# Softmax-attention block with two feed-forward halves: the probabilities in one piece of 512 columns a step

## What was changed

The loop issues all four pairs of a step and then the whole product for the step before, one matmul of 512 columns for each head (four instead of eight instructions a step). ScalarE's copy of the outputs stands behind the fourth exponential of a unit's first step in every unit, as it already did in the last. The inversion of the sums on VectorE is one step later.

```diff
--- before.py
+++ after.py
@@ -32,7 +32,7 @@
 KT = SEQ // P
 STEPS = KT
 LEAD = 3
-INVERT_STEP = 4
+INVERT_STEP = 5
 
 SQ = 32
 
@@ -585,7 +585,7 @@
                             act.wait_ge(pv_done, g - 1)
                         act.activation(probs[:, s % 2, h, :], score_banks[scores[u, s, k][0]], ACT.Exp,
                                        scale=SCALE_QK).then_inc(exp_done, 1)
-                        if u > 0 and (s, k) == ((0, 3) if u == LAST else (0, 1)):
+                        if u > 0 and (s, k) == (0, 3):
                             copy_o(u - 1)
 
 
@@ -973,33 +973,15 @@
                           start=True, stop=True).then_inc(s_ready, 1)
 
 
-            def pv(u, g, c, s, part):
-
-                if part == 0:
-                    pe.wait_ge(exp_done, GH * (STEPS * u + s + 1))
-                    if s == 0 and past(u):
-                        pe.wait_ge(o_copied, u)
-                cols = slice(part * UQ // 2, (part + 1) * UQ // 2)
+            def pv(u, s):
+                pe.wait_ge(exp_done, GH * (STEPS * u + s + 1))
+                if s == 0 and u > 0:
+                    pe.wait_ge(o_copied, u)
+                g = u // 2
                 for h in range(GH):
-                    mm = pe.matmul(ps_o[VW * h:VW * h + DH + 1, cols], v_all[:, g // BG * KT + s, g % BG * GH + h, :],
-                                   probs[:, s % 2, h, cols],
-                                   start=(s == 0 and part == 0), stop=(s == STEPS - 1 and part == 1))
-                if part == 1:
-                    mm.then_inc(pv_done, 1)
-
-            def pv_whole(u, s):
-                before = STEPS * u + s - 1
-                for part in range(2):
-                    pv(before // STEPS, before // STEPS // 2, None, before % STEPS, part)
-
-            def pv_behind(u, g, c, s, part):
-
-                if s > 0:
-                    pv(u, g, c, s - 1, part)
-                elif u == 0:
-                    fill(BLK // 2)
-                elif part == 0:
-                    pv_whole(u, s)
+                    mm = pe.matmul(ps_o[VW * h:VW * h + DH + 1, :], v_all[:, g // BG * KT + s, g % BG * GH + h, :],
+                                   probs[:, s % 2, h, :], start=(s == 0), stop=(s == STEPS - 1))
+                mm.then_inc(pv_done, 1)
 
 
             def last_qk(n):
@@ -1075,12 +1057,10 @@
                         for k, (j, kh) in enumerate(((0, 0), (0, 1), (1, 0), (1, 1))):
                             rows_max(j, kh)
                             scores_b(u, c, half, s, k)
-                            if k == 1 and (z is None or z == 0):
-                                pv_behind(u, g, c, s, 0)
-                        if z is None or z == 0:
-                            pv_behind(u, g, c, s, 1)
+                        if u == 0 and s == 0:
+                            fill(BLK)
                         else:
-                            pv_whole(u, s)
+                            pv((STEPS * u + s - 1) // STEPS, (s - 1) % STEPS)
                         for n, steps in enumerate(PROJ_STEPS):
                             for part in range(2):
                                 if steps[part] == z:
@@ -1090,8 +1070,7 @@
 
             for g in range(GROUPS):
                 group(g, g % NBUF)
-            for part in range(2):
-                pv(2 * GROUPS - 1, GROUPS - 1, 1, STEPS - 1, part)
+            pv(2 * GROUPS - 1, STEPS - 1)
 
 
             def second_hidden(n, c):
```

## The program it belongs to

```python
# x: (4, 1024, 128) f32; HEADS 16, DH 8, HIDDEN 384
x = x + 0.5 * ffn(layernorm(x))     # ffn: (silu(x wg^T) * (x wu^T)) wd^T, weights int8-valued / 127
x = x + attn(layernorm(x))
x = x + 0.5 * ffn(layernorm(x))

def attn(x):
    q, k, v = split(x @ qkv_w.T + qkv_b)                 # 16 heads of 8
    p = softmax(einsum('bhnd,bhmd->bhnm', q, k) / sqrt(8))
    return einsum('bhnm,bmhd->bnhd', p, v) @ out_w.T + out_b
```

## Baseline

| | before |
|---|---|
| median of the runs | 827.18 us (827.03 to 827.21) |
| the profiled execution, its time and its span | 827.3 us, 825.5 us |
| granted TensorE clock | full speed in all 40 slices |
| busy: TensorE matmuls, VectorE, ScalarE | 814.7, 720.9, 630.5 us |
| chain of waits, by engine | PE 92%, ACT 5%, DVE 1% |
| chain of waits, largest lines | L955 35%, L984 34% |
| VectorE's 512 reductions (L672) | 612.1 us busy, 17.0 us idle before them, 15.5 of it until L955 |
| ScalarE's exponentials (L586) | 672 of ps_b and 336 of ps_m, 598 ns each |

### One profiled run, no edit

How to read it: one execution, slowest core, us unless ns; L and a number is a source line. 1 busy time by engine, 2 the same in 40 slices (tenths; PEclk the granted TensorE clock), 3 DMA queues, 4 the chain that set the end, 5 groups by cost and what they waited for, 6 DMA issues and landing times.

```text
span 825.5 us, 17415 instructions
## 1 busy us (share of the span) xinstructions
PE 814.7 (99%) x7024; PEld 345.9 (42%) x7024; DVE 720.9 (87%) x888; ACT 630.5 (76%) x1156; POOL 104.1 (13%) x198
## 2 busy tenths in 40 slices
PE   7999999999999999999999999999999999999998
PEld 5665553333333333333333333333333333344666
DVE  4667789999999999999999999999999999955453
ACT  2342338998988898989988998999899888987231
POOL 4765420000000110000001100000011000003100
PEclk9999999999999999999999999999999999999999
DMA  5226231212212220202031302021312110001111
GB/s 155 71 68 215 93 136 56 52 43 52 46 37 56 69 72 25 66 16 67 15 81 44 82 15 67 19 63 32 79 50 73 43 40 15 16 28 44 41 39 39
DMA packets 29037, 47.95 MB, mean 58 GB/s; under 512 B 9613, under 2 KB 15757, under 8 KB 26909
## 3 DMA queue, kind: packets, MB, share of 16 engines
q1 hardware_dynamic: 28956, 46.84, 20.3%
HBM read 24.77 MB, written 21.76 MB: 56 GB/s over the span
## 4 chain that ended last, share of the span: by engine, by line
PE 92%; ACT 5%; DVE 1%; POOL 1%; DMA 1%; issue 0%; SPq 0%; DVEq 0%; POOLq 0%
PE ps_a L955 35%; PE ps_o L984 34%; PE ps_o L852 5%; PE ps_a L839 3%; PE ps_a L843 2%; PE ps_b L839 2%; ACT probs L586 2%; PE ps_b L843 2%; ACT o_sb L573 2%; PE ps_b L971 2%; PE ps_a L872 1%; PE ps_m L835 1%; PE ps_m L971 1%; PE ps_a L1051 1%; PE ps_o L877 1%; DMA wi<-wd_t 1%
## 5 line engine op out<-in xcount | busy, mean ns | idle before, releaser
L672 DVE TENSOR_REDUCE nmax<-ps_a 128x1 f32<-128x1024 f32 x512 | 612.1, 1220 | 17.0 <-PE ps_a L955 15.5
L586 ACT ACTIVATE probs<-ps_b 128x512 f32<-128x512 f32 x672 | 382.2, 598 | 41.2 <-PE ps_b L971 7.6
L955 PE MATMUL ps_a<-k_stack,q_stack 33*128 33x512 f32 x1024 | 364.7, 441 | 0.2 <-DVE hid L648 0.2
L984 PE MATMUL ps_o<-probs,v_all 128*9 128x256 f32 x4096 | 309.4, 381 | 0.6 <-ACT probs L586 0.6
L971 PE MATMUL ps_b<-q_stack,k_stack 35*128 35x512 f32 x672 | 270.4, 444 | 1.5
L955 PEld LDWEIGHTS ps_a<-k_stack,q_stack 33*128 33x128 f32 x1024 | 152.5, 184 | 211.4 <-DVE nmax L672 183.4
L586 ACT ACTIVATE probs<-ps_m 128x512 f32<-128x512 f32 x336 | 200.9, 598 | 19.5 <-PE ps_m L971 2.0
L971 PE MATMUL ps_m<-q_stack,k_stack 35*128 35x512 f32 x336 | 149.4, 445 | 0.8
L984 PEld LDWEIGHTS ps_o<-probs,v_all 128*9 128x9 f32 x4096 | 64.9, 88 | 179.0 <-ACT probs L586 90.6
L971 PEld LDWEIGHTS ps_b<-q_stack,k_stack 35*128 35x128 f32 x672 | 111.5, 184 | 11.1 <-ACT probs L586 10.2
L506 POOL CAST m_halves<-nmax 128x16 fp32r<-128x16 f32 x32 | 6.3, 198 | 528.1 <-DVE nmax L672 528.0
(11 more groups left out here) (76 smaller groups left out, 411.2 us busy)
## 6 DMA issues: line engine op xcount, KB each, us to landing
q_stack<-q_halves_scratch SPq DMA_DIRECT2D x64, 128.0 KB
k_stack<-k_halves_scratch SPq DMA_DIRECT2D x64, 128.0 KB
outputs_scratch<-o_sb SPq DMA_DIRECT2D x32, 256.0 KB, 2.1
k_halves_scratch<-parts SPq DMA_DIRECT2D x9, 512.0 KB, 3.8
q_halves_scratch<-parts SPq DMA_DIRECT2D x14, 256.0 KB, 2.5
gathered<-outputs_scratch SPq DMA_DIRECT2D x8, 256.0 KB, 3.6
gathered<-inverse_sums_scratch SPq DMA_DIRECT2D x8, 256.0 KB, 3.3
out<-x SPq DMA_DIRECT2D x7, 256.0 KB, 2.3
```

Of the source, the lines that this page charges most:

```text
L586: act.activation(probs[:, s % 2, h, :], score_banks[scores[u, s, k][0]], ACT.Exp, scale=SCALE_QK).then_inc(exp_done, 1)
L672: dve.tensor_reduce(nmax[:, half, j, a, t:t + 1], (bank or ps_a[j])[:, :, :], AX.XY, ALU.max, negate=True).then_inc(max_done, 1)
L955: mm = pe.matmul((bank or ps_a[j])[:, kh, :], q_stack[rows, c, half, a, q0:q0 + P], k_stack[rows, c, a, kh * 512:(kh + 1) * 512], start=Tr ...
L984: mm = pe.matmul(ps_o[VW * h:VW * h + DH + 1, cols], v_all[:, g // BG * KT + s, g % BG * GH + h, :], probs[:, s % 2, h, cols], start=(s == ...
```

## On the chip

The edit cost 4.2% of the run time.

The changed kernel takes 861.78 us (861.73 to 861.82) against 827.11 us for the kernel before (the median of four executions; the first three gave 827.18): a ratio of 1.042, 95% interval 1.0407 to 1.0433, slower by 34.7 us.

What follows compares the result with a forecast made beforehand. TensorE was taken to bound the attention loop, made serial by three score banks: 2.60 us a step against 2.42, plus 44 us over about 245 steps, less 8 at boundaries, net plus 36: 863 us. Predicted 862, range 838 to 869.

Steps and rivals of the forecast that it cites:

- serial loop: Attention loop on TensorE: first score matmul, its exponential, bank release, fourth score matmul, product; 2.60 us a step against 2.42.
- boundary between units: Copying the outputs behind the fourth exponential takes ScalarE's copy out of the middle of a step: 8 us gained.
- links of the loop: Parts of one step: 0.54 to the exponential, 0.60 exponential, 0.05 release, 0.43 fourth score matmul, 0.98 probabilities; sum 2.60 us.
- What merging saves: On TensorE, two pieces run together take 0.98 us, not 1.10, so merging removes 0.12 us of switching per step.
- size of the loss: Attention loop: plus 0.18 us a step in about 245 of the 256 steps, plus 44 us.
- way to the other side: Fourth score matmul doesn't hold TensorE up; VectorE's 2.38 us a step, boundary gain kept, 809 us; a faster kernel given 0.08.

## Looking back

### Why the prediction was right

The kernel's order of work was changed so that TensorE issues all four pairs of score matmuls of a step and then the whole product of probabilities and V in one piece. The forecast was 862 us (its sum gives 863), 838 to 869; measured were 861.78, against 827.11 before. The serial loop that it foretold is the cause, link by link. Its term for the boundary between units came out in size but not for the reason it gave.

**Main cause, shown.** The scores with keys on partitions, which the exponentials read, have three banks of 512 columns for the four matmuls of a step, so the fourth must wait for the step's first exponential. Before, half of the product (0.55 us) stood between the two and covered the wait. After the change nothing does, and first score matmul, exponential, fourth score matmul and product form a serial loop of 2.59 us a step, where TensorE's own work had set 2.42. The waits of these matmuls' weight loads for exponentials rose from 15.7 to 75.5 us. With two more banks and everything else in the loop kept, the wait is gone and the kernel takes 820.34 us instead of 861.78; two more banks in the old order change nothing (826.99 against 827.15). Halving the first exponential of each step gives 822.88 us, halving the fourth, the same saving for ScalarE but outside the loop, 861.20.

**The links of the loop.** Foretold were 0.54 us to the first exponential, 0.60 + 0.05 to the release of the bank, 0.43 from the fourth score matmul to the product, 0.98 for the product: 2.60. The trace has 0.53, 0.65, 0.43 and 0.98: 2.59. The step that could most easily have been missed is 0.43 instead of 0.32: a score matmul whose weight load waited lasts 0.49 to 0.50 us, one with its load done ahead 0.39. The Trainium skill, "TensorE: Matmul & The Clock Gate", section "Step-by-step: what each phase is for", says that a single isolated matmul cannot hide its drain as one in a stream can. The trace agrees in direction, with these durations, but the longer record is one whose weight load starts with it (both at 413.17 us), so it places the 0.1 us at the weight load and not at the drain.

**What merging saves** was put at 0.12 us a step by two pieces run together (0.98 instead of 1.10 us). The piece of 512 columns takes 0.98 too. The saving is real: in the kernel with five banks a step without a wait takes 2.27 us instead of 2.42. With three banks TensorE spends it, and more, waiting.

**The size of the loss** was put at 0.18 us in each of 245 steps, 44 us. Measured are 0.17 us, in seven of the eight steps of a unit.

**The boundary between units** was credited with 8 us of gain, because ScalarE's copy leaves the middle of a step. The amount is about right: eight steps of 0.17 us are 1.36, but a unit grew only from 19.71 to 20.83, so 0.24 came back in each of 29 units, 7.0 us. The reason is another. The sum took all steps at 2.42 us before the change, but the one at the boundary had the whole product in one place already, followed by four pairs, and waited 0.51 us for an exponential. It took 2.75 us then (with two more banks too, as the product there waits for exponentials itself) and takes 2.69 after, so it has no loss to add. The copy delays the first exponential behind it by the same 0.09 us in both kernels (0.62 instead of 0.53). And with the copy moved alone in the old order, the first boundary it acts on grew from 2.31 to 2.80 us, as the next product then waits for the copy. That the loss charged to the boundary steps and the gain credited to the copy nearly cancelled is luck. The new order with the copy back behind the second exponential was not tried.

**The way to the other side**, that the fourth score matmul doesn't really hold TensorE up and VectorE's pace of 2.38 us a step is left, was priced at 809 us. With the wait really taken away, by two more banks, the kernel takes 820.34 us, 11 us more: a unit is 19.49 us, 2.44 a step. In that kernel the third pair of some steps waits 0.24 us for a reduction (61 times between 250 and 650 us, in about 164 steps), and VectorE still idles 27.6 us before its reductions, 25.4 of it until the row-maxima matmuls, against 17.0 in the kernel before the change. That a product of 0.98 us in one block costs VectorE these 0.06 us a step fits the trace, but no run varied it alone; for the 34.7 us it is not the cause.

**What went unforeseen** is TensorE's clock. The changed order leaves TensorE idle for 0.68 us at the loop's start, and in variants with the same gap the granted clock often fell behind it. It did not touch the result itself (all four executions had the full clock).

### What to carry to other kernels

Count, for every ring of buffers, the longest run of producers that are issued back to back: with R buffers, the matmul R places behind the first waits for the first one's consumer, and whatever stood between them was paying for that latency. Moving or merging a block of other work is free only if the latency still fits, so add the chain (producer, consumer, release, the producer that waited, block) and compare it with the engine's plain sum of work before merging two blocks to save 0.12 us a step. Look for a place where the kernel before already has something like the new order: here its boundary steps had a whole product and then four pairs, and took 2.75 us against 2.42. To prove such a loop, shorten the consumer inside it and an equal one outside it: 38 us lay between the two here.

### What the runs showed of the hardware

TensorE's granted clock fell from 2.4 to 1.2 GHz behind short gaps in some executions, and in part of these it stayed down for the whole attention loop. With the filling matmul of the first step behind all four pairs, TensorE idles 0.68 us (123.26 to 123.94) as the loop begins, in the changed kernel too:

```profile
123.94 0.50 PE L955 MATMUL ps_a<-k_stack,q_stack 33*128 33x512 f32 x1 [0.68 <-DVE nmax L672]
```

The windows of the kernel with both pieces of the product behind the fourth pair, which has the same gap, show the fall and the return: window, its length, then for PE, PEld, DVE, ACT and POOL busy us and count, then the granted clock, the DMA share and GB/s.

```profile
123.00:124.00 1.00, 0.37 (x4) 0.00 (x0) 1.00 (x2) 0.83 (x2) 0.00 (x0) 1.00 1.03 410
124.00:125.00 1.00, 0.95 (x5) 0.59 (x6) 1.00 (x1) 0.68 (x2) 0.00 (x0) 0.91 1.04 414
125.00:126.00 1.00, 1.00 (x2) 0.13 (x1) 1.00 (x2) 0.67 (x2) 0.00 (x0) 0.50 0.44 168
...
1095.00:1105.00 10.00, 10.00 (x60) 4.92 (x62) 5.76 (x5) 5.97 (x12) 0.00 (x0) 0.50 0.08 28
...
1125.00:1135.00 10.00, 10.00 (x108) 5.53 (x104) 5.47 (x22) 8.70 (x18) 1.44 (x2) 1.00 0.19 57
```

Of the twelve executions of the four experiment kernels with this first step, nine lost the full clock; of the changed kernel's own four, none did; of twelve with the fill split and no gap there, none. Those twelve ran on another chip than the nine that fell, so they alone don't separate the gap from the chip. On the chip of the nine, the kernel before and its form with five banks, whose loops start without this gap, had a mean of 0.998 or more in all but one of 30 executions (859.74 us at 0.956). The kernel with the copy moved alone has its first step filled but a gap of 0.56 us at the first boundary at which the moved copy acts; it lost the clock in all four, in the profiled one right behind that gap. But a gap of that length is not enough: the kernel before with five banks has one of 0.56 us at each of its 31 boundaries, where the product waits for exponentials, and kept the full clock in all ten executions. So the fall went with the gap at the loop's start, and what decides it stays open. The changed kernel has that gap too and may run the same risk: 861.78 us may be its good case.

A fall could cost 350 us: 1212 to 1216 us against 861 to 864 at the full clock. In the profiled executions of the two kernels where it did, the granted clock did not come back before the attention's end, about 1000 us later, where 128-row projections stand between the scores. With five banks it came back after about 28 us, and with the first exponential halved after about 90. The Trainium skill, "TensorE: Matmul & The Clock Gate", section "What's actually happening", says that by default the clock is throttled and activity releases it. The trace agrees in part: in the falls shown here the clock fell behind an idle TensorE. What released it no run separated: from 1095 to 1105 us the profile has TensorE busy in all of 10 us at a granted clock of 0.50.
